# A graph network on one Trainium2 core: narrower packs, the order of counts and packs, and the ends of two passes moved

## The diff under test

Seven things change together:

- `PACK_FIRST = 56`. Of a pair's two chunks the second is multiplied first, over 96 columns; the first follows, over columns 0 to 55 alone. A further test on POOL, ahead of the existing ones, counts the pairs whose first chunk has more than 56 packed edges.
- `FIRST_REST` goes from 8 to 6 and `REST_SLOTS` from 8 to 7. Worked out from the planner, the last product of pass 1 moves from slot 101 to 103 and that of pass 2 from 73 to 74, and slots with five counts fall from 24 to 16.
- The last six node updates may follow one another by one slot. In pass 2, nodes 43 to 46 go from slots 75, 76, 78 and 79 to 76, 77, 78 and 79.
- `place_packs` gives two packs to slots without counts first, and spreads the other doubles over slots with at most four counts. Doubles in pass 1 go from 43 to 44 and singles from 49 to 48, so that of the 208 packs 141 instead of 140 lie in pass 1 and 67 instead of 68 in pass 2.
- `packed_places` loads every second register only, two a pack, from every second word.
- PE and ACT do two counts ahead of the packs where they did one, and the products' shares are cut to the counts that remain.
- `TABLE_BLOCKS` goes from 3 to 2: ACT makes five of the seven parts of the first table, DVE two.

```diff
--- before.py
+++ after.py
@@ -19,6 +19,7 @@
 WINDOW = 64
 PACK_WINDOW = 96
 PACK_PAIRS = 2
+PACK_FIRST = 56
 SLOTS = 4
 LN_EPS = 1e-5
 CUTOFF = 5.0
@@ -32,13 +33,13 @@
 TILE_STEP, TILES = 11, 18
 LATE_TILES = (0, 5, 10, 15)
 FIRST_BUILD = 10
-FIRST_REST = 8
+FIRST_REST = 6
 BUILD_SLOTS = 12
 LAST_PRODUCT = 6
 FIRST_PRODUCT = 0
 THREE = 3
 SPLIT_FROM = 14
-REST_SLOTS = 8
+REST_SLOTS = 7
 PACK_REST = 12
 CLEAR = 184
 LAST_BEFORE_CLEAR = 15
@@ -116,7 +117,7 @@
     RF = R + FIELDS
     ROWS = PARTS * P
     DVE_BLOCKS = 4
-    TABLE_BLOCKS = 3
+    TABLE_BLOCKS = 2
     QUADS = -(-NB // 4)
     CODES = HIGH * SPAN
     HALF_SPAN = SPAN // 2
@@ -140,7 +141,7 @@
             limit = last_edge(j)
             ready = max([n + 1 for n, g in enumerate(plan.groups) if g <= limit]
                         + [s + 1 for t, s in add_slots.items() if first_group(t) <= limit])
-            at = max(at + spacing, ready)
+            at = max(at + (1 if j > NB - 7 else spacing), ready)
             if at < slots:
                 plan.updates[int(at)] = j
             else:
@@ -213,6 +214,10 @@
         slots += [(1, SLOT_COUNT[1])] * BETWEEN
         slots += [(2, n) for n in range(SLOT_COUNT[2] - PACK_REST)]
         slot_of, rest, share = [], False, 0.0
+
+        def counts(m):
+            return len(PLAN[1].onehots.get(m - 1, []))
+
         for i, (c, n) in enumerate(slots):
             q = len(slot_of)
             if rest or q == NG:
@@ -220,11 +225,14 @@
                 continue
             here = [q]
             if c == 1 and n < SLOT_COUNT[1]:
-                left = SLOT_COUNT[1] - QUIET_SLOTS - n
-                share += max(0, NG - q + (NG - 1 - q) // SUPER_GROUPS - len(slots) + i) / left
-                if share >= 1 and q % SUPER_GROUPS < SUPER_GROUPS - 1:
+                light = [m for m in range(n, SLOT_COUNT[1] - QUIET_SLOTS) if not counts(m)]
+                medium = [m for m in range(n, SLOT_COUNT[1] - QUIET_SLOTS) if 0 < counts(m) <= CHUNKS]
+                if n in medium:
+                    wanted = NG - q + (NG - 1 - q) // SUPER_GROUPS - len(slots) + i - max(0, len(light) - 2)
+                    share += max(0, wanted) / len(medium)
+                if (n in light or n in medium and share >= 1) and q % SUPER_GROUPS < SUPER_GROUPS - 1:
                     here.append(q + 1)
-                    share -= 1
+                    share -= n in medium
             PLAN[c].packs.setdefault(n, []).extend(here)
             slot_of += [(c, n)] * len(here)
             rest = len(slot_of) % SUPER_GROUPS == 0
@@ -1062,6 +1070,7 @@
             pool.wait_ge(sums_ready, 1)
             over(sum_row[:, 0:full - 5], sum_row[:, 6:full + 1], -P)
             pair_totals = total_row.rearrange("a (c t) -> a c t", t=2)
+            count_over(pair_totals[:, :, 0:1], PACK_FIRST)
             both = like(test_row, pair_totals[:, :, 0:1])
             link(gps.tensor_tensor(both, pair_totals[:, :, 0:1], pair_totals[:, :, 1:2], ALU.add))
             count_over(both, PACK_WINDOW)
@@ -1264,10 +1273,11 @@
                 if not batch:
                     return {}
                 _, at = nc.values_load_multi_w_load_instructions(
-                    pack_at[0:1, batch[0] * CHUNKS:(batch[-1] + 1) * CHUNKS], engines=[ACTIVATION],
+                    pack_at[0:1, batch[0] * CHUNKS:(batch[-1] + 1) * CHUNKS].rearrange(
+                        "a (n t) -> a n t", t=2)[:, :, 0], engines=[ACTIVATION],
                     min_val=0, max_val=SUPER,
                     skip_runtime_bounds_check_because="the fast path has been tested for it")
-                return {q: at[i * CHUNKS:(i + 1) * CHUNKS] for i, q in enumerate(batch)}
+                return {q: at[i * PACK_PAIRS:(i + 1) * PACK_PAIRS] for i, q in enumerate(batch)}
 
             def pack_out(q, batch, at):
                 act.wait_ge(packed, batch[-1] + 1)
@@ -1275,7 +1285,7 @@
                 act.wait_ge(packed_zero, ZERO_PARTS * (run + 1))
                 for pair in range(PACK_PAIRS):
                     wait(act, packed_out, q * PACK_PAIRS + pair)
-                    nc.scalar.copy(packed_T[:, run % 2, bass.ds(at[2 * pair], PACK_WINDOW)],
+                    nc.scalar.copy(packed_T[:, run % 2, bass.ds(at[pair], PACK_WINDOW)],
                                    packed_columns(batch.index(q), pair)).then_inc(packed_out, 1)
 
             def node_2(j):
@@ -1311,11 +1321,11 @@
                         if c == 1 and n < PARTS:
                             split_high(2 * n)
                             split_high(2 * n + 1)
-                        for chunk, column in counted[0:1]:
+                        for chunk, column in counted[0:2]:
                             copy_chunk(b, *chunk, column)
                         for q in packs:
                             pack_out(q, packs, places[q])
-                        for chunk, column in counted[1:]:
+                        for chunk, column in counted[2:]:
                             copy_chunk(b, *chunk, column)
                         if c == 2 and update_at(plan, n - 1) is not None:
                             node_2(update_at(plan, n - 1))
@@ -2114,10 +2124,11 @@
                 pe.wait_ge(pack_ready, q + 1)
                 wait(pe, packed_out, PACK_PAIRS * batch[0])
                 wait(pe, packed_read, q // SUPER_GROUPS)
-                for k in range(CHUNKS):
-                    pair = k // PACK_PAIRS
-                    last = mm(packed_columns(batch.index(q), pair), edge_in[:, s, k, :],
-                              pack_onehot[:, q % 2, k, :], start=(k % 2 == 0), stop=(k % 2 == 1))
+                for pair in range(PACK_PAIRS):
+                    to, k = packed_columns(batch.index(q), pair), 2 * pair
+                    mm(to, edge_in[:, s, k + 1, :], pack_onehot[:, q % 2, k + 1, :], start=True, stop=False)
+                    last = mm(to[:, 0:PACK_FIRST], edge_in[:, s, k, :], pack_onehot[:, q % 2, k, 0:PACK_FIRST],
+                              start=False, stop=True)
                 last.then_inc(packed, 1)
 
             def turn_packed(run):
@@ -2227,23 +2238,19 @@
                     for n in range(SLOT_COUNT[c]):
                         counted = plan.onehots.get(n - 1, [])
                         pieces = plan.products.get(n, [])
-                        begins = bool(pieces) and pieces[0][1] == 0
-                        shares = spread(len(pieces), max(1, len(counted) - begins))
+                        shares = spread(len(pieces), max(1, len(counted) - 1))
                         packs = plan.packs.get(n, [])
                         if n in plan.ends:
                             turn_packed(plan.ends[n])
                         sum_window(c, n)
-                        for chunk in counted[0:1]:
+                        for chunk in counted[0:2]:
                             count_chunk(*chunk)
                         for q in packs:
                             pack(q, packs)
-                        if begins:
-                            for chunk in counted[1:2]:
-                                count_chunk(*chunk)
                         for i, share in enumerate(shares):
                             for k in share:
                                 multiply(c, *pieces[k])
-                            for chunk in counted[1 + begins + i:2 + begins + i]:
+                            for chunk in counted[2 + i:3 + i]:
                                 count_chunk(*chunk)
                         nodes_at(n)
                     pe.wait_ge(chunk_copied, TILE_CHUNKS * (len(KEPT) + 1 if c == 1 else TILES))
```

## The program it belongs to

```python
h = relu(layernorm(x))
h = segment_sum((h @ W1)[src] * norm, dst) + b1      # 256 wide; norm = dinv[src] * dinv[dst]
x = x + segment_sum((h @ W2)[src] * norm, dst) + b2  # back to 128
h = relu(layernorm(x))
C = 0.5 * (cos(w * pi / 5) + 1) * (w < 5)            # w: the edge's distance
W = (silu(edge_attr @ mlp_w1 + mlp_b1) @ mlp_w2 + mlp_b2) * C
msg = (h @ lin1_w)[src] * W
agg = segment_sum(msg, dst) / max(count, 1)
x = x + silu(agg @ lin2_w + lin2_b) @ lin_w + lin_b
```

## The kernel as it stood

| | before |
|---|---|
| median of 3 runs | 1403.37 us |
| the profiled execution | 1403.79 us |
| its span, first to last instruction | 1402.0 us |
| PE busy | 1238.9 us (88%) |
| POOL busy | 1034.1 us (74%) |
| DVE busy | 923.8 us (66%) |
| ACT busy | 581.0 us (41%) |

### Its profile

How to read it: one execution, slowest core, us unless ns; L and a number is a source line. 1 busy time by engine, 2 the same in 40 slices (tenths; PEclk the granted TensorE clock), 3 DMA queues, 4 the chain that set the end, 5 groups by cost and what they waited for, 6 DMA issues and landing times.

```text
span 1402.0 us, 36567 instructions
## 1 busy us (share of the span) xinstructions
PE 1238.9 (88%) x12470; PEld 1082.1 (77%) x12470; DVE 923.8 (66%) x3249; ACT 581.0 (41%) x1289; POOL 1034.1 (74%) x1039
## 2 busy tenths in 40 slices
PE   5357999999999998995699999999996798999996
PEld 2246888988988887894699999999996465676674
DVE  7986777787878885875255566466555454565564
ACT  6657665676665674661133224223210111221221
POOL 9777777777777776775777777777777477777773
PEclk9956999999999999996799999999998698989997
DMA  5346677667777776678778878968867424535532
GB/s 140 96 129 182 187 219 208 207 206 211 207 208 200 213 208 182 201 210 234 211 216 251 245 213 248 262 198 244 260 179 196 112 64 121 120 93 120 121 97 62
DMA packets 260404, 255.29 MB, mean 182 GB/s; under 512 B 136277, under 2 KB 217866, under 8 KB 259319
## 3 DMA queue, kind: packets, MB, share of 16 engines
q1 hardware_dynamic: 217335, 165.00, 40.8%
q0 software_dynamic: 42880, 87.88, 23.5%
HBM read 182.45 MB, written 70.31 MB: 180 GB/s over the span
## 4 chain that ended last, share of the span: by engine, by line
PE 56%; POOL 19%; issue 9%; DVE 6%; ACT 4%; DMA 4%; ACTq 2%; SPq 0%; DVEq 0%; POOLq 0%
PE ps_product L2145 27%; POOL ring_parts L1077 19%; PE ps_pack L2119 8%; PE ps_banks L2101 8%; PE ps_banks L2083 4%; ACT adjacency L1229 3%; ACT packed_T L1278 1%; DMA ring_parts<-node_table,src_idx 1%; PE ps_banks L2189 1%; DMA ring_parts<-node_table,packed_src 1%; PE ps_pack L2127 1%; DMA edge_in<-in_edge_attr_dram 1%; PE ps_banks L2285 1%; DVE z_nodes L1454 1%; PE ps_node L2170 1%
## 5 line engine op out<-in xcount | busy, mean ns | idle before, releaser
L2145 PE MATMUL ps_product<-adjacency,table_parts 128*128 128x232 bf16 x4704 | 551.3, 264 | 0.0
L1077 POOL DMA_INDIRECT ring_parts<-node_table,src_idx x384 | 380.9, 992 | 143.4 <-issue 112.4
L1077 POOL DMA_INDIRECT ring_parts<-node_table_parts,src_idx x384 | 392.7, 1023 | 122.4 <-issue 114.9
L2145 PEld LDWEIGHTS ps_product<-adjacency,table_parts 128*128 128x128 bf16 x4704 | 458.5, 99 | 6.9
L1229 ACT CAST adjacency<-ps_banks 128x550 f32 x504 | 337.4, 669 | 266.7 <-PE ps_banks L2101 212.3
L1077 POOL DMA_INDIRECT ring_parts<-node_table,packed_src x216 | 206.1, 954 | 80.3 <-issue 64.6
L2101 PE MATMUL ps_banks<-code_onehot,lo_onehot 128*128 128x400 bf16 (+2 forms) x1494 | 235.3, 267 | 27.7 <-ACT adjacency L1229 21.5
L1631 DVE TENSOR_SCALAR code_onehot<-code_iota,code_T 128x600 bf16<-128x600 bf16 x504 | 183.1, 386 | 59.5 <-PE ps_banks L2101 57.4
L2101 PEld LDWEIGHTS ps_banks<-code_onehot,lo_onehot 128*128 128x128 bf16 x1494 | 150.7, 116 | 76.7 <-issue 29.0
L1278 ACT COPY packed_T<-ps_pack 67x96 f32 x416 | 98.1, 236 | 220.7 <-PE ps_pack L2119 173.1
L2119 PE MATMUL ps_pack<-pack_onehot,edge_in 128*67 128x96 f32 x1664 | 171.0, 252 | 12.8 <-DMA edge_in<-in_edge_attr_dram 6.5
(11 more groups left out here) (282 smaller groups left out, 1360.9 us busy)
## 6 DMA issues: line engine op xcount, KB each, us to landing
kept_tiles<-adjacency SPq DMA_DIRECT2D x98, 406.0 KB
adjacency<-kept_tiles SPq DMA_DIRECT2D x98, 406.0 KB
edge_in<-in_edge_attr_dram SPq DMA_DIRECT2D x207, 128.0 KB
packed_attr<-packed_T SPq DMA_DIRECT2D x8, 864.0 KB, 8.2
adjacency<-packed_attr SPq DMA_DIRECT2D x6, 1152.0 KB, 9.2
ring_parts<-node_table,src_idx POOLq DMA_INDIRECT x384
ring_parts<-node_table_parts,src_idx POOLq DMA_INDIRECT x384
node_table_parts<-table_parts SPq DMA_DIRECT2D x7, 672.0 KB
```

Source lines behind the costliest of these rows:

```text
L1077: gps.indirect_dma_start(to, None, rows, bass.IndirectOffsetOnAxis(index, 0)).then_inc(gathered[s], 16)
L2145: product = mm(ps_product[:, 0:COLS], table_parts[:, k, part, :], adjacency[:, buffer_of(c, tile), k, :], start=(k == 0 and part == 0), st ...
```

## Measured

Run time went down by 0.65%.

The changed kernel takes **1392.23 us** (median of 3 runs, 1392.11 to 1394.52) against 1403.37: ratio 0.9935, interval 0.9911 to 0.9959. Run again beside other kernels it took 1395.95 against 1402.34 there, ratio 0.9944 (0.9924 to 0.9964). The profiled execution took 1392.11 us with a span of 1389.8, so 11.7 less than the one of before, and 12.2 by the spans.

The account below looks back on a forecast made before the run. PE held 56% of the chain, but its savings were capped by POOL's waits: head -1.0, pass 1 -5.3, pass 2 -7.6, sum -13.9, from 1403.8 to 1389.9, median 1389.5 us. Range 1381 to 1406; forecast case 1384 to 1396.

Parts of the forecast that it names:

- The frame: Both passes: PE's savings shorten them only by POOL's 5.3 + 8.0 us of waits, unless gathers themselves become shorter.
- Narrow packs: PE's packs: a 56-column record takes 59 ns instead of 82.5, saving 0.095 us a pack, 19.8 us over 208 packs.
- Pass 2: Second pass: PE 9.5 us ahead at slot 64, more than POOL's 8.0 of waits; 0.4 left, so -7.6 us.
- the later products: Pass 2, slot 64: later tile starts leave PE 12 products fewer behind it, 3.6 us.
- Pass 1: First pass: PE goes from 5.43 to 5.29 us a slot, under POOL's 5.31, so POOL's waits go: -5.3 us.
- POOL eats the gain: Rival, both passes: gathers lengthen by a third more, 14 us, so no change, 1403 us; chance 0.14.
- Register loads: ACT's strided loads: -0.24 to +0.38 us a double pack, +0.19 a single; covered by 90.3 us of waits, nothing taken.
- The rival's price: Rival ACT, pass 1: strided registers cost 0.19 us a single pack, 0.38 a double, 25.8 in all; 1407 us, chance 0.12.
- The head: Before the first gather: the tests now set the flag, first gather at 64.5 instead of 65.58, -1.0 us.

Follow-up runs that it names:

- the second execution: The changed kernel with nothing altered, profiled a second time: 1397.8 us, the highest of its six.
- the two experiments: Changed kernel with wide packs (PACK_FIRST 96) again: 1399.14 us, ratio 0.9988; kernel before with narrow packs alone: 1396.84 us, ratio 0.9967.
- the kernel before with the stall alone removed: Kernel before, a counted tile's seven stores spread one a slot over seven slots instead of two a slot over four: 1403.44 us, ratio 1.0011.

## Looking back

### Why the prediction was right, step by step

The frame held: POOL's waits bound what PE's savings can bring, and the whole gain is those waits, the head, and what the gathers do. 1392.2 lies in the forecast's own range of 1384 to 1396; 11.1 of the 13.9 us arrived. That the sum comes so near is in part luck: by the table, pass 1 brought 2.6 us less than forecast and pass 2 brought 2.7 more, and the two cancel.

*Narrow packs.* PE's timeline of a double pack in the changed kernel:

```profile
486.77 0.33 PE L2129 MATMUL ps_pack<-pack_onehot,edge_in 128*67 128x96 f32 x2
...
487.79 0.27 PE L2130 MATMUL ps_pack<-pack_onehot,edge_in 128*67 128x56 f32 x2
487.90 0.76 PE L2156 MATMUL ps_product<-adjacency,table_parts 128*128 128x232 bf16 x6
```

1.13 us instead of the 1.32 of the earlier trace rows, 0.095 a pack, which is the value forecast. But two errors cancel in it. From a narrow record to the next start it is 49 to 61 ns, 55 in the mean of the kernel, not 59; from a wide one 82 to 95, 86 in the mean, where the forecast left it at 82.5.

*Pass 2* (-10.3, forecast -7.6). All 8.0 us of waits went. The 2.3 beyond them are gathers (320.3 us busy against 322.6), which no step had; in the second execution they took 321.4, and the pass 423.0, which is -7.3. The forecast needed both the packs and the later products. That the packs do not suffice, and that the rest without them does not either, the two experiments show; that it is the later products is not shown: with the ends undone alone POOL waits 3.0 us, and no time is lost that can be seen.

*Pass 1* (-2.7, forecast -5.3) is the mis-sized term. The waits went, but not for the reason given. The prediction set PE's mean rate, which narrower packs bring to 5.29 us a slot, against POOL's 5.31; the waits came from one stall, ACT's long register loads and a low granted clock of PE behind them, and they are gone with wide packs too. And 2.6 us of the 5.3 came back as longer gathers, a small part of the rival "POOL eats the gain"; the kernel before with the stall alone removed shows the same exchange and no gain over its runs. That POOL now leads in pass 1 shows on PE too: before its sums it is idle 13.8 us that are put down to issue, where it was 2.4.

*Register loads.* The rival's price came true. By line, the changed kernel's loads in pass 1 and 2, then before's in pass 2:

```profile
L1275 ACTq TENSOR_LOAD <-pack_at x88: 479/889/3082, 140.0 to 631.8; - x88
...
L1275 ACTq TENSOR_LOAD <-pack_at x65: 471/478/610, 687.9 to 1026.4; - x65
```

```profile
L1266 ACTq TENSOR_LOAD <-pack_at x67: 307/310/526, 686.0 to 1046.5; - x67
```

Two strided registers take 0.48 us and four 0.89, where four adjacent took 0.31 and eight 0.54: each further strided register costs about 0.2 us, each further adjacent one about 0.06. The Trainium skill (Runtime: NRT & Kernel Launch, Instruction fetch mechanics) has about 200 ns a register, and by its terms means registers loaded from HBM. These words lie in SBUF: the strided ones come near it (240 and 220 each), the adjacent ones do not (68 each). As forecast, none of it showed in the time. PE's waits for ACT in pass 1 fell from 18.4 us to 8.7, while ACT waits for PE longer than before. Undone one at a time, the two counts, the ends and the places give 14.2, 14.1 and 13.4, and adjacent registers 4.3: in these traces, one of each kernel, the three orders each took waits away and the strided registers gave some back. The waits of the changed kernel:

```profile
ACT adjacency L1238 <- PE ps_banks L2111: 107.0, 98, 4.0
...
PE ps_banks L2111 <- ACT adjacency L1238: 8.7, 26, 0.8
```

*The head* (-0.9, forecast -1.0). ACT now makes five of the seven blocks of every part of the table (not five of the parts), and as forecast the tests set the flag. POOL's last test ends at 61.4, later than the 60.5 forecast (the blocks start 0.7 us later in this execution, at 43.25), DVE's flag is written at 62.9, and the gather follows 1.8 us behind it:

```profile
59.43 1.94 POOL L1044 TENSOR_TENSOR violations<-violations,test_flags 1x832 f32<-1x832 f32 x1
...
62.75 0.14 DVE L1536 CAST fast_i<-fast 1x1 int32<-1x1 f32 x1
```

Narrow packs alone, with the added test and the old shares, begin their first gather at 66.28, later than the 65.58 of before: it is not the test that makes the head shorter.

*Not in the sum:* the two stretches between stages, +0.7 and +0.8. The first fits the table loads, queued two slots later: the four kernels with `FIRST_REST` 8 have 10.9 to 11.7 us there, the ten executions with 6 have 11.6 to 13.5. The second did not come again: run again, the changed kernel has 14.9 us there, as before.

### What to carry to other kernels

When two engines run at nearly one rate, count the waits of the one that ends last: that sum caps what a saving on the other can bring, as long as its own instructions do not change in length. Look where these waits stand before you explain them by a mean rate: here those of one pass all followed a single stall. And look at what lengthens the bound engine's own instructions: the clearing moved off DVE brought more than half of what the whole change did.

### What the runs showed of the hardware that was not expected

Register loads of ACT stretched to 5.37 us while the DMA engines were full (share about 1.0), and took no more than 1.13 at that place with the DMA thinned out. In that thinned-out kernel one load was still as long (5.45 us, at 219.3), and it met a share of 0.92. In the kernel before, 178 such loads start between 139 and 640 us. Nine of them took over 1.5 us, and all nine found the DMA engines at 0.95 or more in their first microsecond; 42 others did so too and were shorter. So a register load has no fixed price, and what singles out the long ones among those under full DMA is not shown.

A gather takes longer beside DVE's memset: the one shown 2.16 us instead of 0.95. The Trainium skill (SBUF — State Buffer, Who interferes with whom) states that DVE in its two-port modes and GpSimd block each other, and names copies and operations with a scalar among those that can take them. For the memset the run agrees with a block (the lengthening beside it went from 14.1 us to 0.2 when the clearing moved to ACT), though that list does not have memset, and the page speaks of it for another chip only. For the small copies of edge fields the runs do not show one: with and without them on DVE the gathers are as long (441.4 and 442.4 us in pass 1).
